# Keys projected in two halves, last context products cut by query tile, and the sums over w2 moved ahead of the FFN, in an attention and FFN kernel on eight cores

## The chip, the cores and the metric

The kernel runs on the 8 cores of one Trainium2 chip. Each core has its own TensorE (matmuls, PE in the profile), VectorE (DVE), ScalarE (ACT), GpSimd (POOL) and SyncE (SP, which issues the DMAs here), its own SBUF and eight PSUM banks. The time of a run is the device time in microseconds (us) of the slowest core. The cores do not talk to each other.

## The reference, cut to what matters

```
# 4 sequences, S = 512, D = 256, 16 heads of 16, F = 1024
q = heads(layernorm(x) @ Wq.T + bq)
k, v = heads(ctx @ Wk.T + bk), heads(ctx @ Wv.T + bv)
scores = q k.T / 4, kept where |i - j| <= 64, softmax
x = x + (softmax @ v) @ Wo.T + bo
h = gelu(layernorm(x) @ (a1 * sign(w1)).T + b1)      # a1: mean |w1| of a row
x = x + h @ (a2 * sign(w2)).T + b2                   # a2: mean |w2| of a row
```

Weights of the FFN are their signs, times one factor for each output row. So the kernel multiplies by signs and scales afterwards; the factors `alpha1` (8 columns of 128) and `alpha2` (2 columns of 128) are sums of absolute values over the input dimension.

## The kernel before, in words

A core takes one half of one sequence: 256 queries (two tiles of 128) and the 320 keys that they can see. Each engine runs its own list of instructions in the order written, and semaphores tie the lists together. Nothing is reordered by a planner: the order in the file is the order on each engine.

The parts in time:

- **Loads.** SP issues, in this order, x, `first` (ctx, 2 x 320 columns, and the first half of Wk), `second` (first half of Wq, small tables, all biases), wv0, `rest`, bo, w1, w2, wo.
- **Head.** DVE and POOL work out the layernorm of x, PE turns it (L654). PE then projects the first 128 key rows (`project(... wk0 ...)`, L659, two matmuls of 320 columns), the queries (L663), and half of the values (L665, a product into bank 7). ACT adds the bias to the keys (`add_bias`, L357) and to the queries (L358). From the keys, DVE (L419, three heads of a unit) and POOL (L248, one) make `k_diag`, keys laid out block by block with zeros for the other heads. PE's `scores(0)` waits for both, for the queries, and then fills six PSUM banks.
- **Middle.** PE goes on with the second key rows (L669), the other half of the value product (L670), the shifts by the maximum (`shift`, L590, a matmul that subtracts it and waits for DVE's `max_diag`), the second queries (L674), and `scores(1)` (L677), which also waits for POOL's four `k_diag` blocks. ACT takes the exponentials.
- **Context.** There are four units of four heads: 0 and 1 belong to the first 128 columns (m = 0), 2 and 3 to the second (m = 1). `context(u)` (L593 to L621) multiplies the probabilities of a unit by the values: 22 small matmuls for a unit, 10 for query tile 0 and 12 for tile 1. The profile shows two records for each, 20 and 24. For m = 1 the two tiles lie in different banks; `divide` on DVE (L449) turns a finished tile into `attn_q`, one DVE reciprocal and one multiplication.
- **Output projection.** PE turns `attn_q` (`turn_attention`, L626), ACT copies it with the bias of the values (`attn`, L372 and L376), PE multiplies by Wo (`attention_out`, L636) on top of x (`residual`, L632). Ahead of the two `divide(1, t)` DVE has, in this order, `divide(0)`, the split of x (L503, L505) and |w1| (L508).
- **Second layernorm and FFN.** DVE (L402, L404, L408, L413) and POOL (L242, L244) work out the layernorm. Meanwhile PE sums |w1| (`total_size`, L643, 8 matmuls, 16 records). Then PE turns both tiles (L719, L712) and runs the FFN, `hidden` (L733) and `ffn_out` (L748), each value split into a high and a low part. POOL adds up |w1| for `alpha1` (L322); after the layernorm it adds up |w2| (L325 on 512 columns, L327 on 256), and PE sums the two columns of `alpha2` behind `hidden(3)` (L761 to L763). DVE reads `alpha2` just ahead of the result (L536).

## Time and profile before

| | |
|---|---|
| median of 3 runs | 48.81 us (48.67 to 49.95) |
| profiled execution | 48.81 us; span of its slowest core (core 2) 47.1 us, so 1.7 us lie outside the span |
| spans of the cores | 46.5 to 47.1 us, granted clock 0.996 to 1.000 |
| PE | 41.2 us busy (87%), 422 matmul records |
| PEld (weight loads) | 32.7 us (69%) |
| DVE, ACT, POOL | 29.8, 22.6 and 22.2 us |
| chain that ended last | PE 69%, DVE 9%, DMA 7%, POOL 3%, issue 3%, ACT 1% |

Busy times of engines overlap and do not add up to the span. The chain of waits is followed back from the last instruction; a piece of it is time that something ended last in. Records of matmuls overlap, so the chain's own pieces show what a group of matmuls costs in a row, while the timeline shows each from start to end.

### The profile page before, as it was taken

The numbers are of one execution on the slowest core, as the hardware profiler recorded it, in microseconds if no ns is written. First come the engines' busy times: TensorE is split into PE (matmuls) and PEld (weight loads), VectorE is DVE, ScalarE is ACT, GpSimd is POOL, SyncE is SP. The second block draws the span as 40 slices with busy tenths as digits, with TensorE's granted clock in tenths as the row PEclk, the third lists the DMA queues.
The fourth block names the chain that finished last, engine by engine and source line by source line (L and its number), as shares of the span: only waits on it lengthen the run. The fifth ranks groups of instructions, "written<-read, shape, count | busy, mean of one in ns | idle before, by whom it ended". The sixth has DMA issues, their size and how long they took to land.

```text
span 47.1 us, 1098 instructions; the slowest of 8 cores (46.5 to 47.1 us)
## 1 busy us (share of the span) xinstructions
PE 41.2 (87%) x422; PEld 32.7 (69%) x422; DVE 29.8 (63%) x79; ACT 22.6 (48%) x42; POOL 22.2 (47%) x49
## 2 busy tenths in 40 slices
PE   0999839949999979999999999999999999999500
PEld 0532227809977749975868877889976999999300
DVE  2843773180899970699994599614698099994700
ACT  3900003440003789980919994049319999840000
POOL 4983563188400887779216000990799006060000
PEclk9999999999999999999999999999999999999998
DMA  0299886599989500000000000000000000000041
GB/s 0 77 317 209 209 235 211 157 293 348 362 341 350 200 28 14 0 0 0 0 0 7 14 0 0 0 7 0 14 0 0 0 0 0 0 0 0 0 165 57
DMA packets 1589, 4.25 MB, mean 90 GB/s; under 512 B 176, under 2 KB 816, under 8 KB 1328
## 3 DMA queue, kind: packets, MB, share of 16 engines
q1 hardware_dynamic: 1584, 4.19, 28.0%
q8 instruction: 3, 0.05, 0.4%
q14 instruction: 2, 0.02, 0.1%
HBM read 3.93 MB, written 0.26 MB: 89 GB/s over the span
## 4 chain that ended last, share of the span: by engine, by line
PE 69%; DVE 9%; DMA 7%; POOL 3%; issue 3%; ACT 1%; DVEq 0%; POOLq 0%; ACTq 0%
PE bank L602 14%; PE bank L571 11%; PE bank L552 11%; PE bank L733 9%; DMA x_in<-x 7%; PE bank L748 7%; PE bank L590 5%; PE bank L636 3%; DVE k_diag L419 3%; POOL rstd L244 2%; DVE norm L413 2%; DVE stats L402 2%; DVE y L541 2%; PE bank L654 2%; PE bank L578 2%
## 5 line engine op out<-in xcount | busy, mean ns | idle before, releaser
L432 DVE TRANSPOSE_TENSOR_REDUCE part_max<-bank 128x16 f32<-128x512 f32 (+2 forms) x12 | 6.3, 567 | 3.2 <-PE bank L578 3.2
L571 PEld LDWEIGHTS bank<-q_t,k_diag 64*128 64x128 f32 x80 | 5.6, 187 | 1.6 <-ACT q_t L352 1.1
L602 PE MATMUL bank<-v_ones,probs 128*64 128x68 f32 (+1 forms) x176 | 6.6, 229 | 0.0
L571 PE MATMUL bank<-q_t,k_diag 64*128 64x160 f32 (+4 forms) x80 | 5.8, 279 | 0.9 <-DVE k_diag L419 0.6
L341 ACT ACTIVATE probs<-bank 128x512 f32<-128x512 f32 (+2 forms) x12 | 5.1, 499 | 2.6 <-PE bank L590 2.6
L602 PEld LDWEIGHTS bank<-v_ones,probs 128*64 128x64 f32 (+1 forms) x176 | 5.4, 127 | 1.3 <-issue 0.6
L548 PE MATMUL bank<-ones 128*128 128x512 f32 (+1 forms) x6 | 4.6, 946 | 1.1 <-DVE ones L463 1.1
L248 POOL TENSOR_SCALAR k_diag<-k_t,second 128x320 f32<-128x320 f32 x5 | 2.8, 571 | 4.9 <-ACT k_t L352 4.9
L389 ACT ACTIVATE hid<-bank,second,alpha 128x256 f32<-128x256 f32 x8 | 4.1, 570 | 0.4 <-PE bank L733 0.4
L346 ACT ACTIVATE sign<-w 128x1024 fp32r<-128x1024 f32 x4 | 4.2, 1061 | 0.0
L322 POOL TENSOR_TENSOR size<-abs 128x1024 f32<-128x1024 f32 x1 | 2.4, 2362 | 4.0 <-DVE abs L508 4.0
L548 PEld LDWEIGHTS bank<-ones 128*128 128x128 f32 x6 | 1.8, 328 | 3.2 <-issue 2.1
L748 PE MATMUL bank<-hid_lo,sign 128*128 128x256 f32 x16 | 3.9, 282 | 0.0
L748 PE MATMUL bank<-hid_hi,sign 128*128 128x256 f32 x16 | 3.9, 280 | 0.0
L196 POOL COPY v_ones<-v_t 32x320 f32<-32x320 f32 x6 | 2.8, 462 | 2.4 <-DVE v_t L426 2.2
L352 ACT ACTIVATE k_t<-bank,second 128x320 f32<-128x320 f32 x2 | 1.1, 528 | 5.8 <-PE bank L552 5.8
L191 DVE TENSOR_TENSOR hid_lo<-hid,hid_hi 128x256 fp32r<-128x256 f32 x6 | 3.4, 569 | 0.2
L590 PE MATMUL bank<-max_diag,quad_ones 128*128 128x512 f32 (+1 forms) x12 | 3.4, 387 | 0.0
L191 POOL TENSOR_TENSOR hid_lo<-hid,hid_hi 128x256 fp32r<-128x256 f32 x2 | 1.5, 737 | 3.9 <-DVE hid_hi L530 3.9
L733 PE MATMUL bank<-n_hi,sign 128*128 128x256 f32 x16 | 3.2, 290 | 0.0
L733 PE MATMUL bank<-n_lo,sign 128*128 128x256 f32 x16 | 3.0, 282 | 0.0
L748 PEld LDWEIGHTS bank<-hid_hi,sign 128*128 128x128 f32 x16 | 3.0, 189 | 0.0
(94 smaller groups left out, 84.4 us busy)
## 6 DMA issues: line engine op xcount, KB each, us to landing
w<-w_t SPq DMA_DIRECT2D x2, 1024.0 KB, 11.4
first<-ctx_wk SPq DMA_DIRECT2D x1, 448.0 KB, 4.4
rest<-w_rest SPq DMA_DIRECT2D x1, 384.0 KB, 7.3
x_in<-x SPq DMA_DIRECT2D x1, 256.0 KB, 3.5
wo<-wo_t SPq DMA_DIRECT2D x1, 256.0 KB, 12.7
y_out<-y SPq DMA_DIRECT2D x2, 128.0 KB, 1.9
second<-wq_tables SPq DMA_DIRECT2D x1, 186.0 KB, 5.1
wv<-wv_t SPq DMA_DIRECT2D x1, 128.0 KB, 5.8
```

What stands on the lines that cost most here:

```text
L191: return eng.tensor_tensor(lo, whole, hi.bitcast(F32), ALU.subtract)
L341: act.activation(probs[:, u, 2 * NQ * n + a:2 * NQ * n + b], score_bank(u, n)[:, a:b], ACT.Exp, scale=SCALE).then_inc(probs_ready, 1)
L346: act.activation(dst.rearrange("p a b -> p (a b)")[:, width * half:width * (half + 1)], w.rearrange("p a b -> p (a b)")[:, width * half:wi ...
L389: act.activation(hid[:, n, :], bank[hidden_bank[n % RING]][:, 0:NQ], ACT.Gelu, bias=b1[:, n:n + 1], scale=alpha1[:, n:n + 1]).then_inc(hid ...
L432: own.mark(dve.tensor_reduce(top[:, (2 * NQ * n + a) // KB:(2 * NQ * n + b) // KB], score_bank(u, n)[:, a:b].rearrange("p (a b) -> p a b", ...
L548: pe.matmul(bank[spare_bank][:, 0:n], ones[:, :], part(ones[:, :], [0, n // P], [1, P]), start=True, stop=True)
L552: return pe.matmul(to, w[:, c, :], src[:, c, :], start=(c == 0), stop=(c == C - 1))
L571: pe.matmul(score_bank(u, n)[:, at + KB * i0:at + KB * i1], k_diag[rows, m, j, :], q_t[rows, m, KB * i0:KB * i1], start=(k == 0), stop=Fal ...
L590: pe.matmul(to, quad_ones[:, :], top, start=False, stop=True, skip_group_check=True).then_inc(shifted, 1)
L602: return pe.matmul(to[q0 % P:q0 % P + width, at + ROW * side:at + ROW * (side + 1)], probs[:, u, slot + q0:slot + q0 + width], v_ones[:, u ...
L733: ins = pe.matmul(bank[hidden_bank[n % RING]][:, 0:NQ], sign1[:, c, P * n:P * (n + 1)], (n2_hi, n2_lo)[h][:, c, :], start=(h == 0 and c == 0),
L748: ins = pe.matmul(bank[ffn_bank[c]][:, 0:NQ], sign2[:, n, P * c:P * (c + 1)], (hid_hi, hid_lo)[h][:, n, :], start=(n == 0 and h == 0), sto ...
```

## The change

Four things are written differently.

- **Load.** `first` is laid out flat and loaded by two DMAs with a semaphore each: the first holds ctx columns 0 to 159 of both chunks and wk0 (128 x 576), the second ctx columns 160 to 319 (128 x 320). SP has one DMA more to issue, ahead of `second`, wv0 and all others. Products over all 320 columns read ctx in two runs.
- **First keys.** They are projected as two halves of 160 columns, in banks 6 and 7; ACT adds the bias to each half, DVE and POOL make `k_diag` of each half (six DVE instructions for three, two on POOL for one). The first value product, which also writes bank 7, waits for the second half's bias. The second value product moves from behind the second keys to just ahead of `scores(1)`.
- **Context.** `context(u, tiles)` takes the tiles to do. The order of the tail on PE is new (below), and `divide(1, t)` waits for `context_made` 3 + t.
- **Sums over w2.** POOL's two adds (now L327, L329) stand ahead of the adds over w1; PE's two matmuls stand directly behind the eight over w1; both results lie in bank 6, and DVE reads both ahead of the FFN, `alpha2` first.

```diff
+SPLIT = C * (NK // 2 + P)
...
-        norm1_bank, k_bank, q_bank, v_bank = (3, 4), 6, (5, 6), 7
+        norm1_bank, k_bank, q_bank, v_bank = (3, 4), (6, 7), (5, 6), 7
...
-        proj_bank, alpha1_bank, alpha2_bank = (0, 3), 6, 7
+        proj_bank, alpha_bank = (0, 3), 6
...
-            sp.dma_start(first[:, :, :], ctx_wk).then_inc(first_loaded, 16)
+            for h, (a, b) in enumerate(((0, SPLIT), (SPLIT, C * PACK))):
+                sp.dma_start(first[:, a:b], ctx_wk[:, a:b]).then_inc(first_loaded[h], 16)
             sp.dma_start(second[:, :], wq_tables).then_inc(second_loaded, 16)
             sp.dma_start(wv0[:, :, :], wv_t).then_inc(wv0_loaded, 16)
...
-            pool.wait_ge(k_ready, 1)
-            key_block(0, HU - 1).then_inc(k_diag_pool, 1)
+            for h in range(2):
+                pool.wait_ge(k_ready, h + 1)
+                i = key_block(0, HU - 1, NJ // 2 * h, NJ // 2 * (h + 1))
+            i.then_inc(k_diag_pool, 1)
...
             values(1, range(HU // 2, HU))
+            own.mark(pool.tensor_tensor(abs2[:, 0:2 * D], abs2[:, 0:2 * D], abs2[:, 2 * D:4 * D], ALU.add))
+            own.wait()
+            pool.tensor_tensor(size2[:, :], abs2[:, 0:D], abs2[:, D:2 * D], ALU.add).then_inc(size2_ready, 1)
             pool.wait_ge(abs1_ready, 1)
             pool.tensor_tensor(size1[:, :], abs1[:, 0, :], abs1[:, 1, :], ALU.add).then_inc(size1_ready, 1)
             rstds(stats2_ready, rstd2_ready, mv2, rstd2)
-            own.wait()
-            own.mark(pool.tensor_tensor(abs2[:, 0:2 * D], abs2[:, 0:2 * D], abs2[:, 2 * D:4 * D], ALU.add))
-            own.wait()
-            pool.tensor_tensor(size2[:, :], abs2[:, 0:D], abs2[:, D:2 * D], ALU.add).then_inc(size2_ready, 1)
             for n in LO_ON_POOL:
                 pool.wait_ge(hid_hi_ready, n + 1)
...
-            add_bias(k_t[:, 0, :], bank[k_bank][:, 0:NK], bk[:, 0:1], k_made, 1, k_ready)
+            for h in range(2):
+                add_bias(k_t[:, 0, NK // 2 * h:NK // 2 * (h + 1)], bank[k_bank[h]][:, 0:NK // 2], bk[:, 0:1],
+                         k_made, h + 1, k_ready)
             add_bias(q_t[:, 0, :], bank[q_bank[0]][:, 0:NQ], bq[:, 0:1], q_made, 1, q0_ready)
-            add_bias(k_t[:, 1, :], bank[k_bank][:, 0:NK], bk[:, 1:2], k_made, 2, k_ready)
+            add_bias(k_t[:, 1, :], bank[k_bank[0]][:, 0:NK], bk[:, 1:2], k_made, 3, k_ready)
...
-                dve.wait_ge(k_ready, 1)
-                for p in heads:
-                    i = dve.tensor_scalar(k_diag[:, 0, :, KB * p:KB * (p + 1)],
-                                          k_t[:, 0, :].rearrange("r (j k) -> r j k", k=KB),
-                                          head_mask[:, p:p + 1], None, ALU.mult)
+                for h in range(2):
+                    dve.wait_ge(k_ready, h + 1)
+                    for p in heads:
+                        i = dve.tensor_scalar(k_diag[:, 0, NJ // 2 * h:NJ // 2 * (h + 1), KB * p:KB * (p + 1)],
+                                              k_t[:, 0, NK // 2 * h:NK // 2 * (h + 1)].rearrange(
+                                                  "r (j k) -> r j k", k=KB),
+                                              head_mask[:, p:p + 1], None, ALU.mult)
                 i.then_inc(k_diag_dve, 1)
...
-                dve.wait_ge(context_made, 4 + t)
+                dve.wait_ge(context_made, 3 + t)
                 divide(1, t, 1)
...
             dve.wait_ge(alpha1_made, 1)
-            dve.tensor_scalar(alpha1[:, :], bank[alpha1_bank][:, 0:FC], 1.0 / D, None,
+            dve.wait_ge(alpha2_made, 1)
+            alpha2_read = own.mark(dve.tensor_scalar(alpha2[:, :], bank[alpha_bank][:, FC:FC + C], 1.0 / F, None,
+                                                     ALU.mult))
+            own.wait()
+            dve.tensor_scalar(alpha1[:, :], bank[alpha_bank][:, 0:FC], 1.0 / D, None,
                               ALU.mult).then_inc(alpha1_ready, 1)
...
-                for tiles in ((0, 1),) if m == 0 else ((0,), (1,)):
-                    for n in range(BANKS):
-                        pe.wait_ge(probs_ready, BANKS * u + n + 1)
-                        for b, j in FULL[n]:
-                            if b // 2 in tiles:
-                                group = b % 2 if m == 0 else b
-                                tile(b, j, None, group not in seen and side == 0)
-                                seen.add(group)
-                    for b, j in EDGE:
+                for n in range(BANKS):
+                    pe.wait_ge(probs_ready, BANKS * u + n + 1)
+                    for b, j in FULL[n]:
                         if b // 2 in tiles:
-                            ins = tile(b, j, int(j > 2 * b))
-                    if m == 0 or side == 1 or tiles == (1,):
-                        ins.then_inc(context_made, 1)
+                            group = b % 2 if m == 0 else b
+                            tile(b, j, None, group not in seen and side == 0)
+                            seen.add(group)
+                for b, j in EDGE:
+                    if b // 2 in tiles:
+                        ins = tile(b, j, int(j > 2 * b))
+                if m == 0 or side == 1:
+                    ins.then_inc(context_made, 1)
...
-            pe.wait_ge(first_loaded, 16)
-            project(bank[k_bank][:, 0:NK], wk0, ctx_in, k_made)
+            for h in range(2):
+                pe.wait_ge(first_loaded[h], 16)
+                project(bank[k_bank[h]][:, 0:NK // 2], wk0, [ctx_half[h][:, c, :] for c in range(C)], k_made)
             pe.wait_ge(second_loaded, 16)
             pe.wait_ge(norm1_t_act, 1)
             pe.wait_ge(norm1_t_dve, 1)
-            project(bank[q_bank[0]][:, 0:NQ], wq0, norm1_t, q_made)
+            project(bank[q_bank[0]][:, 0:NQ], wq0, norm1_in, q_made)
             pe.wait_ge(wv0_loaded, 16)
+            pe.wait_ge(k_ready, 2)
             product(bank[v_bank][:, 0:NK], wv[0], ctx_in, 0)
             pe.wait_ge(q0_ready, 1)
             scores(0)
             pe.wait_ge(rest_loaded, 16)
-            project(bank[k_bank][:, 0:NK], wk1, ctx_in, k_made)
-            product(bank[v_bank][:, 0:NK], wv[0], ctx_in, 1).then_inc(v_made, 1)
+            project(bank[k_bank[0]][:, 0:NK], wk1, ctx_in, k_made)
             pe.wait_ge(quads_made, 1)
             shift(0)
-            pe.wait_ge(k_ready, 2)
-            project(bank[q_bank[1]][:, 0:NQ], wq1, norm1_t, q_made)
+            pe.wait_ge(k_ready, 3)
+            project(bank[q_bank[1]][:, 0:NQ], wq1, norm1_in, q_made)
             shift(1)
+            product(bank[v_bank][:, 0:NK], wv[0], ctx_in, 1).then_inc(v_made, 1)
             pe.wait_ge(q1_ready, 1)
             scores(1)
...
-            context(2)
+            context(2, [0])
+            context(3, [0])
             turn_attention(0, 0)
             turn_attention(0, 1)
-            context(3)
+            context(2, [1])
             pe.wait_ge(x_split, 1)
             pe.wait_ge(ident_r_ready, 1)
+            residual(0)
+            turn_attention(1, 0)
             pe.wait_ge(wo_loaded, 16)
             pe.wait_ge(attn_ready, 1)
-            residual(0)
             attention_out(0, 0)
-            turn_attention(1, 0)
+            context(3, [1])
+            pe.wait_ge(attn_ready, 2)
+            attention_out(0, 1)
             residual(1)
+            attention_out(1, 0)
             turn_attention(1, 1)
-            attention_out(1, 0)
-            for t in range(TT):
-                pe.wait_ge(attn_ready, 2 + t)
-                attention_out(t, 1)
+            pe.wait_ge(attn_ready, 3)
+            attention_out(1, 1)
             pe.wait_ge(size1_ready, 1)
             for n in range(FC):
-                total_size(size1, alpha1_bank, n, alpha1_made, FC - 1, P)
+                total_size(size1, n, 0, alpha1_made, FC - 1, P)
+            pe.wait_ge(size2_ready, 1)
+            for n in range(C):
+                total_size(size2, n, FC, alpha2_made, C - 1, 1)
...
-            pe.wait_ge(size2_ready, 1)
-            for n in range(C):
-                total_size(size2, alpha2_bank, n, alpha2_made, C - 1, 1)
```

PE's list of the tail before, from the turn of the first half's attention to the sums over w1 (L602 are context products, here those of unit 3; L626 turns, L632 is x, L636 is Wo):

```order
L626 MATMUL bank<-ident,attn_q 128x128 [waits attn_q_ready] x2
...
L602 MATMUL bank<-v_ones,probs 32x68 x4
L632 MATMUL bank<-x_hi,ident_r 128x256 [waits wo_loaded,attn_ready,ident_r_ready,x_split]
L632 MATMUL bank<-x_lo,ident_r 128x256
L636 MATMUL bank<-wo,attn 128x256
L626 MATMUL bank<-ident,attn_q 128x128 [waits attn_q_ready]
L632 MATMUL bank<-x_hi,ident_r 128x256
L632 MATMUL bank<-x_lo,ident_r 128x256
L626 MATMUL bank<-ident,attn_q 128x128 [waits attn_q_ready]
L636 MATMUL bank<-wo,attn 128x256
L636 MATMUL bank<-wo,attn 128x256 [waits attn_ready] x2
L643 MATMUL bank<-ones,size 128x128 [waits size1_ready]
```

All products of units 2 and 3 stand ahead of the first use of `attn_q` of the second half. PE's list in the changed kernel, from the first matmul on x (L646) to the sums (L657); L640 turns, L650 is Wo, L617 are the products of unit 3 for tile 1:

```order
L646 MATMUL bank<-x_hi,ident_r 128x256 [waits ident_r_ready,x_split]
L646 MATMUL bank<-x_lo,ident_r 128x256
L640 MATMUL bank<-ident,attn_q 128x128 [waits attn_q_ready]
L650 MATMUL bank<-wo,attn 128x256 [waits attn_ready,wo_loaded]
...
L617 MATMUL bank<-v_ones,probs 32x68 x4
L650 MATMUL bank<-wo,attn 128x256 [waits attn_ready]
L646 MATMUL bank<-x_hi,ident_r 128x256
L646 MATMUL bank<-x_lo,ident_r 128x256
L650 MATMUL bank<-wo,attn 128x256
L640 MATMUL bank<-ident,attn_q 128x128 [waits attn_q_ready]
L650 MATMUL bank<-wo,attn 128x256 [waits attn_ready]
L657 MATMUL bank<-ones,size 128x128 [waits size1_ready]
```

The turn of tile 0 now stands ahead of the last 12 context products (those of unit 3 for tile 1), and the turn of tile 1 directly ahead of the Wo product that needs it.

POOL's list in the changed kernel, from the adds over w2 (L324, L327, L329) and the values (L199) to the second layernorm (L246):

```order
L324 TENSOR_TENSOR abs<-abs 128x1024 [waits abs2_ready,v_ready]
L199 COPY v_ones<-v_t 32x20x16 [waits v_turned,pool_done]
L199 COPY v_ones<-v_t 32x20x16
L327 TENSOR_TENSOR abs<-abs 128x512 [waits v_ready]
L329 TENSOR_TENSOR size<-abs 128x256 [waits pool_done]
L331 TENSOR_TENSOR size<-abs 128x1024 [waits abs1_ready]
L246 TENSOR_TENSOR rstd<-mv,eps 128x1 [waits stats2_ready]
```

L327 and L329 stood behind the second layernorm before; now they follow the values at once.

## Rows read from the trace of the kernel before

**Rows 1.** Chain of waits, head: start us, us, what.

```profile
7.46 1.09 PE bank L552 x4
9.28 1.19 DVE k_diag L419 x3
```

**Rows 2.** Timeline, head, ACT: start us, us, instruction, idle before it.

```profile
8.64 0.53 ACT L352 ACTIVATE k_t<-bank,second 128x320 f32<-128x320 f32 x1 [0.87 <-PE bank L552]
9.44 0.47 ACT L352 ACTIVATE q_t<-bank,second 128x256 f32<-128x256 f32 x1 [0.27 <-PE bank L552]
```

**Rows 3.** Instructions of line 419: duration ns min/median/max, first and last start.

```profile
L419 DVE TENSOR_SCALAR k_diag<-k_t,second x3: 368/389/584, 9.3 to 10.1; 128x320 f32<-128x320 f32 x3
```

**Rows 4.** Groups by form, DVE: busy us, mean ns of one.

```profile
L530 DVE CAST hid_hi<-hid 128x256 fp32r<-128x256 f32 x8 | 2.1, 286 | 1.1 <-ACT hid L389 1.1
L503 DVE CAST x_hi<-x_bo 128x512 fp32r<-128x512 f32 x1 | 0.4, 416 | 0.0
```

**Rows 5.** Timeline of core 3 (span 47.0 us), SP and PE, head.

```profile
2.17 0.43 SPq L223 DMA_DIRECT2D wv<-wv_t  x1
9.71 0.81 PE L552 MATMUL bank<-first,wv 128*128 128x320 f32 x2 [0.40 <-DMA wv<-wv_t]
```

**Rows 6.** Chain of waits, middle, and timeline of DVE and POOL there.

```profile
17.32 0.29 issue
14.43 0.42 DVE L444 TENSOR_TENSOR max_diag<-second,bank 128x256 fp32r<-128x256 f32 x1
15.45 2.06 POOL L248 TENSOR_SCALAR k_diag<-k_t,second 128x320 f32<-128x320 f32 x4 [3.13 <-ACT k_t L352]
```

**Rows 7.** Chain of waits, from the context products to the FFN.

```profile
22.62 1.47 PE bank L602 x44
...
28.42 1.75 PE bank L602 x44
30.18 0.43 PE bank L632 x2
...
31.39 0.11 PE bank L626
31.50 0.88 PE bank L636 x4
...
34.66 0.44 PE bank L719 x2
35.10 0.22 PE bank L712 x2
...
38.03 0.34 PE bank L643 x4
```

**Rows 8.** Timeline, tail: POOL, DVE, ACT and PE.

```profile
24.48 1.02 POOL L196 COPY v_ones<-v_t 32x320 f32<-32x320 f32 x2 [1.85 <-DVE v_t L426]
27.06 0.42 DVE L503 CAST x_hi<-x_bo 128x512 fp32r<-128x512 f32 x1
28.11 1.22 DVE L508 TENSOR_SCALAR abs<-w 128x2048 uint32<-128x2048 uint32 x1
29.59 0.29 DVE L457 TENSOR_TENSOR attn_q<-bank,inv 128x128 f32<-128x128 f32 x1
31.18 0.72 ACT L376 ACTIVATE attn<-bank,second 128x128 f32<-128x128 f32 x2 [2.25 <-PE bank L626]
31.23 0.27 PE L626 MATMUL bank<-ident,attn_q 128*128 128x128 f32 x1
```

**Rows 9.** Timeline, POOL: the adds over w2.

```profile
34.44 1.27 POOL L325 TENSOR_TENSOR abs<-abs 128x512 f32<-128x512 f32 x1
35.79 0.74 POOL L327 TENSOR_TENSOR size<-abs 128x256 f32<-128x256 f32 x1
```

**Rows 10.** Instructions of line 191: duration ns min/median/max, first and last start.

```profile
L191 DVE TENSOR_TENSOR hid_lo<-hid,hid_hi x6: 424/426/861, 37.9 to 42.5; 128x256 fp32r<-128x256 f32 x6
L191 POOL TENSOR_TENSOR hid_lo<-hid,hid_hi x2: 732/737/742, 39.2 to 41.2; 128x256 fp32r<-128x256 f32 x2
```

More of the change, by code:

```diff
@@ L308, in _ @@
                                ALU.add).then_inc(x_bo_ready, 1)
-            pool.wait_ge(k_ready, 2)
+            pool.wait_ge(k_ready, 3)
             for p in range(HU):
@@ L533, in _ @@
                     hid_low(dve, n).then_inc(hid_lo_dve, 1)
-            dve.wait_ge(alpha2_made, 1)
-            own.mark(dve.tensor_scalar(alpha2[:, :], bank[alpha2_bank][:, 0:C], 1.0 / F, None, ALU.mult))
-            own.wait()
+            own.wait(alpha2_read)
             for c in range(C):
@@ L551, in product @@
             def product(to, w, src, c):
-                return pe.matmul(to, w[:, c, :], src[:, c, :], start=(c == 0), stop=(c == C - 1))
+                return pe.matmul(to, w[:, c, :], src[c], start=(c == 0), stop=(c == C - 1))
+            ctx_in = [part(first[:, SPLIT // C * c:], [SPLIT + (NK // 2 - SPLIT // C) * c, 2], [1, NK // 2])
+                      for c in range(C)]
+            norm1_in = [norm1_t[:, c, :] for c in range(C)]
             def project(to, w, src, made):
@@ L591, in shift, with context @@
                               skip_group_check=True).then_inc(shifted, 1)
-            def context(u):
+            def context(u, tiles=range(TT)):
                 m, side = u // 2, u % 2
```

26 lines of the change are left out of this document (15 added, 11 removed).

## The prediction

> **What bounds the kernel now.** I read the chain of waits first. From the start of the scores, just after the last `k_diag` ends at 10.47 us [rows 1], to the last FFN product it is TensorE (PE) nearly throughout: the reader is to see that its pieces follow one another without a hole but for one of 0.29 us [rows 6] and the layernorm ahead of the FFN. So what PE has to do, and each wait put in front of it, goes straight into the time. The head is bound by something else: after the keys are projected [rows 1], ACT adds the bias [rows 2], DVE makes three `k_diag` in a row, 1.19 us [rows 1], and only then do the scores start. Then I read the timeline of the tail on all engines, because there PE's new order meets results that come from DVE and ACT. The sum is made against the profiled execution, 48.81 us, which is also the median of the runs. A measurement of this kernel can tell about 2%, that is 1.0 us.
>
> **Head: first keys in halves.** PE work is the same, two matmuls of 160 columns twice: half of 1.09 us after 7.46 [rows 1] is 8.0, where ACT is free. ACT took 0.53 for 320 columns and 0.47 for 256 [rows 2], 0.9 ns a column, so 0.38 for 160: half 0 has its bias at 8.46 instead of all at 9.17, half 1 at 9.0. DVE now runs six instructions for three. A DVE cast takes 286 ns on 256 elements and 416 on 512 [rows 4], so half the elements take off a third, not a half. Three took 1.19, a step of 0.40; the first was slowed (584 ns against 368 and 389 [rows 3]) while POOL made its own block beside it, and this meeting now comes once or twice. Six at 0.22 to 0.27, plus 0.2 for each meeting, are 1.6 to 1.8 us from 8.57 on: done at 10.2 to 10.4 against 10.47. Gain 0.1 to 0.3, taken 0.2. It can be no more than 0.5, since the queries are ready only at 9.91 [rows 2] and their projection is not earlier.
>
> The split load gains nothing where the first halves wait for the turned x, as on this core: the keys' projection followed the turn without a wait for a load. It costs one more DMA issue, 0.43 us on SP's queue [rows 5], for `second`, wv0 and all behind. On core 3, nearly as long as core 2, the first value product waited for wv0 until 9.71 and ran to 10.5 [rows 5], and the scores started behind it. Such a core gains nothing and may lose up to 0.5. In the forecast I leave the landings as they are (the bytes ahead of wv0 are the same); the late landing is a rival.
>
> **Middle.** The second value product (0.55 for 320 columns, half of 1.09) leaves its place ahead of the first shift. There PE would now wait for DVE's `max_diag`, done at 14.85 [rows 6], 1.34 after the scores end, where the keys alone take 1.2: a wait of 0.1, so the shift starts 0.4 earlier. The product then stands ahead of `scores(1)`, where PE idled 0.29 because POOL's four key blocks were done only at 17.51 [rows 6]. By addition (shift 0.55, queries 0.89, a wait under 0.1, shift 0.55, product 0.55) PE reaches `scores(1)` at 17.6, as before: worth 0 (bounds 0 and +0.2). The values are turned on DVE some 0.4 later, ahead of the next scores; were they needed sooner, that 0.4 would be paid.
>
> **Tail: three places.** Times here are before the head's gain.
>
> 1. *Turn of tile 0.* Through the first residual everything ended at 30.61 [rows 7]. The new list has 24 of the context records behind it; at 1.75 us for 44 [rows 7] that is 0.96, so PE is there at 29.65. But DVE finishes that tile's `attn_q` only at 29.88 [rows 8]: its context is now done at about 27.9, yet in DVE's list x and |w1| (28.11, 1.22 us [rows 8]) stand ahead of the division and are not moved. PE waits, and the turn from a stop takes 0.27 [rows 8] instead of the 0.11 it costs in a row [rows 7]. PE ends it at 30.19 instead of 29.76: **+0.43** (bounds 0.3 and 0.5). This wait was hidden by the 24 records before.
> 2. *POOL beside DVE.* The values on POOL end at 25.50 [rows 8]; the adds over w2, 1.27 and 0.74 us [rows 9], follow at once, to 27.55. DVE's cast of x starts at 27.06 [rows 8], in the middle of the second. The trace shows two such meetings. DVE's `hid_lo` takes 424 ns, but 861 when POOL's own (737 ns) is under way [rows 10]; DVE's `k_diag`, like the cast an instruction with one input tile, was stretched by 0.2 [rows 3]. Everything to the wait of place 1 is a chain on DVE, so it adds in full. I take **+0.2**, by the nearer of the two (bounds 0 and 0.45). By the Trainium skill (SBUF — State Buffer, "Who interferes with whom") the cast, if it runs in a two-port mode, would be fully blocked until POOL's add is over, which would make this term 0.45; the first row agrees with it, the second less.
> 3. *Turn of tile 1.* Before, ACT's copy of it (0.36, half of 0.72 [rows 8]) ran beside three other Wo and residual pieces. Now the Wo product that needs it comes directly behind: hop 0.04, copy 0.36, hop 0.04, and about 0.2 to fill PE again (transposes take 0.44 from a stop, 0.22 in a row [rows 7]): **+0.6** (bounds 0.4 and 0.7). Waits of `divide(1, 1)` are covered by the residual and a Wo product.
>
> **Boundary to the FFN.** Before, the last Wo product ended at 32.82 (31.50 + 0.88, and 0.44 for the last two records [rows 7]) and the transposes of the layernorm began at 34.66: 1.84, of which the sums over w1 fill, say, 1.8. That delay was just covered. After, PE does both sums, 1.8 + 0.34 [rows 7], and the layernorm (DVE takes both tiles' statistics before it normalizes either, so it too counts from the last Wo product, 1.84) is ready first: +0.30. Behind the sums the transposes run in a row: −0.22. The 0.34 goes away behind `hidden(3)`, where PE was the bound: −0.34. Net **−0.26** (bounds −0.34 and −0.2). DVE's read of `alpha2`, now ahead of `alpha1`, lies beside eight FFN matmuls and costs nothing; without that cover it would cost 0.2.
>
> **Sum:** −0.2 + 0 + 0.43 + 0.2 + 0.6 − 0.26 = +0.77, so 48.81 + 0.77 = 49.6 us. The tail's first tile does reach the layernorm earlier, but its partner does not, and the sums behind it are in PE's list.
>
> **Rivals.**
>
> - *The pair is held for the whole instruction.* Only the cast matters: it starts when POOL's add ends, and everything behind moves by 0.45 instead of 0.2: 49.6 + 0.25 = 49.85 us. For it speaks `hid_lo` [rows 10], against it that `k_diag` was stretched by 0.2 and not by POOL's whole instruction [rows 3]. Chance 13%. This is how the page of the Trainium skill named above has it.
> - *Late loads (slower side).* The added issue delays wv0 and `second` on a core where they were already late, as core 3. From the point where wv0 lands after the queries are projected plus the `k_diag` time, that is 9.7 there, each delay goes into the scores: up to 0.43, and the 0.2 gain is lost: 49.6 + 0.63 = 50.2 us. For it: core 3's wait [rows 5]. Against: a transfer that is late by its bytes, not by its issue, doesn't move. Chance 15%.
> - *Gain side.* The head gets its full 0.5 and the context products of units 2 and 3, cut by tile, run at the rate of unit 0 (1.47 for 44 records against 1.75 [rows 7]), 0.5 over both, while place 1 closes up to 0.2 and place 3 stays: 48.81 − 0.5 − 0.5 + 0.2 + 0.6 − 0.26 = 48.35 us. Against it: nothing in the new order changes which column groups follow one another inside a tile, and an earlier PE waits longer at place 1. Chance 12%.
> - *It all cancels.* The waits of places 1 and 3 are at their low bounds and the cast is not held: 48.81 − 0.3 + 0.3 + 0 + 0.4 − 0.3 = 48.9 us. Chance 10%.
>
> **The numbers.** The forecast keeps 50%, at 49.6 us. Above 49.8 (2%) lie the late loads, two thirds of the first rival and some 3 in 10 of the forecast's own spread (the bounds of places 1 to 3): 38%. Below 47.8 lies half of the gain side: 6%. Within 2%: 56%. The range of 8 in 10 is 48.5 to 50.2: it leaves out most of the gain side below (about 1 in 10) and the part of the late loads above their price (another).
>
> **What would show it.** The scores on core 2 start 0.1 to 0.3 earlier after six `k_diag`; PE goes without a stop into `scores(1)`; an idle time of PE ahead of the turn of tile 0, released by DVE's `attn_q`, 0.3 to 0.8; the cast of x longer than 0.42; an idle time of 0.4 to 0.5 ahead of the last Wo product, released by ACT's `attn`; no idle time ahead of the transposes; FFN pieces without the 0.34. The prediction is wrong if the waits at places 1 and 3 are not there, or if the scores start over 0.4 earlier, or later than before.

## The result, and the profile after

The changed kernel took 50.22 us (median of 4 runs, 50.05 to 51.26). The kernel before, run beside it, took 48.74 us (48.52 to 49.95). The ratio is 1.031, with a 95% interval of 1.025 to 1.037: **slower**, by 1.5 us, where +0.77 us was forecast. The prediction is wrong: it gave 56% to a time within 2% and 38% to a slower one, the time lies just outside its range of 48.5 to 50.2 us, and the effect was nearly twice the forecast. In some executions of every kernel here, the kernel before too, a core has a late head (by 1 to 1.5 us) or the cores of a die have a lower granted clock, and a difference is read from cores and executions that show neither.

The page of the changed kernel's profiled execution (50.05 us; the slowest core is core 3):

```profile
span 48.3 us, 1114 instructions; the slowest of 8 cores (47.9 to 48.3 us)
PE 42.2 (87%) x426; PEld 33.1 (69%) x426; DVE 31.2 (64%) x82; ACT 22.7 (47%) x43; POOL 22.1 (46%) x50
PE 64%; DVE 18%; DMA 6%; issue 4%; POOL 2%; ACT 1%; DVEq 0%; POOLq 0%
```

The last line gives the shares of the chain that ended last. DVE's share has doubled (9% before) and PE's has fallen from 69% to 64%. PE is busy for 1.0 us more; the rest is PE waiting, and mostly for DVE.

**Where the 1.5 us came from.** I cut each core's timeline at five first instructions of PE: the first `scores(0)`, the first `scores(1)`, the first of `context(0)`, the first transpose ahead of the FFN, the first of `hidden`. Each number below is the median over the 8 cores of one profiled execution. From the first scores on, they agree between the cores within 0.03 us.

| stage, us | before | after | difference |
|---|---|---|---|
| first normalization (L413, L420) to scores(0) | 4.52 | 4.55 | +0.03 |
| scores(0) to scores(1) | 7.04 | 7.24 | +0.20 |
| scores(1) to context(0) | 4.94 | 4.96 | +0.02 |
| context(0) to the transposes | 12.11 | 13.96 | +1.85 |
| transposes to hidden | 1.24 | 1.20 | −0.04 |
| hidden to the last FFN product | 8.25 | 7.91 | −0.34 |
| from scores(0) on | 33.58 | 35.27 | +1.69 |

The chain of waits of the changed kernel in the head and middle (start, us, what):

```profile
9.68 0.58 issue
...
14.13 0.43 DVE max_diag L453
...
14.70 0.80 PE bank L605 x3
15.50 0.89 PE bank L563 x4
16.39 0.62 PE bank L605 x3
17.01 0.56 PE bank L563 x2
```

The 0.58 of "issue" ends at the first scores. The timeline has what they waited for, the six half `k_diag`, of which the last ends at 10.16:

```profile
8.34 1.81 DVE L427 TENSOR_SCALAR k_diag<-k_t,second 128x160 f32<-128x160 f32 x6 [0.79 <-ACT k_t L357]
```

DVE's `max_diag` now stands in the chain: before, PE reached the first shift after the value product, when `max_diag` was done. The first shift starts from a stop (PE was idle ahead of it) and takes 0.80 here; both shifts of unit 0 and 1 took 0.55 to 0.56 in the chain of the kernel before. The second shift waits for DVE's second `max_diag`. The timelines show it, before (core 2) and after (core 3):

```profile
16.01 0.42 DVE L444 TENSOR_TENSOR max_diag<-second,bank 128x256 fp32r<-128x256 f32 x1
16.49 0.83 PE L590 MATMUL bank<-max_diag,quad_ones 128*128 128x512 f32 x3
```

```profile
15.72 0.42 DVE L453 TENSOR_TENSOR max_diag<-second,bank 128x256 fp32r<-128x256 f32 x1
16.19 0.82 PE L605 MATMUL bank<-max_diag,quad_ones 128*128 128x512 f32 x3
```

In both kernels, on all eight cores, that `max_diag` ends 5.87 to 5.88 us after the start of the first scores, the second shift starts 0.05 behind it, and it ends 6.74 to 6.76 us after the start of the scores. So the product taken out from ahead of the shifts bought nothing there. PE leaves the second shift at 17.01, and the moved value product (0.56) fills the place of the old idle 0.29 [rows 6] and overfills it.

The same chain in the tail:

```profile
26.26 0.27 DVE inv L462
...
27.04 0.83 DVE x_hi L512
...
27.90 0.69 DVE x_lo L514
28.59 1.14 DVE abs L517
...
29.88 0.30 DVE attn_q L466
...
30.23 0.33 PE bank L640
30.56 0.44 PE bank L650 x2
31.00 0.88 PE bank L617 x24
31.88 0.63 PE bank L650 x2
...
33.32 0.38 ACT attn L383
...
33.74 0.70 PE bank L650 x2
34.44 2.13 PE bank L657 x20
```

For 4 us, from 26.26 to 30.18, the chain is DVE's list: the division of the first half (units 0 and 1), the two parts of x, |w1|, and only then the division that PE waits for. Before, this stretch of the chain was all PE, in a row from the context products to the output products. Then come three things: the turn takes 0.33 (0.11 in a row [rows 7]); the output product behind the context products takes 0.63 (an output product in a row takes 0.43 to 0.44); and ACT's copy stands bare ahead of the last output product, which takes 0.70.

The timeline of the changed kernel has the stretched cast and the idle times (in brackets, with what ended them):

```profile
26.86 0.73 POOL L329 TENSOR_TENSOR size<-abs 128x256 f32<-128x256 f32 x1
26.96 0.91 DVE L512 CAST x_hi<-x_bo 128x512 fp32r<-128x512 f32 x1
30.23 0.33 PE L640 MATMUL bank<-ident,attn_q 128*128 128x128 f32 x1 [0.60 <-DVE attn_q L466]
33.74 0.70 PE L650 MATMUL bank<-wo,attn 128*128 128x256 f32 x2 [0.46 <-ACT attn L383]
```

The cast took 0.42 before [rows 8] and takes 0.91 now: it starts 0.1 behind POOL's add and ends at 27.87, 0.28 after that add has ended at 27.59.

### The profile page after: what moved, and what is told of

It reads as the page before. It is cut to its first block, busy times and chain, and to the rows that moved or that the text cites. A ratio compares the mean times of both kernels' runs of the same rounds, so it can differ in the third digit from the quotient of the medians.

```text
span 48.3 us, 1114 instructions; the slowest of 8 cores (47.9 to 48.3 us)
## 1 busy us (share of the span) xinstructions
PE 42.2 (87%) x426; PEld 33.1 (69%) x426; DVE 31.2 (64%) x82; ACT 22.7 (47%) x43; POOL 22.1 (46%) x50
## 4 chain that ended last, share of the span: by engine, by line
PE 64%; DVE 18%; DMA 6%; issue 4%; POOL 2%; ACT 1%; DVEq 0%; POOLq 0%
PE bank L563 11%; PE bank L755 8%; PE bank L617 8%; PE bank L586 8%; PE bank L770 7%; PE bank L605 6%; DMA x_in<-x 6%; PE bank L650 5%; DVE part_max L441 4%; PE bank L657 4%; DVE abs L517 2%; PE bank L668 2%; DVE y L552 2%; DVE x_hi L512 2%; DVE attn_q L466 2%
## 5 line engine op out<-in xcount | busy, mean ns | idle before, releaser
L617 PE MATMUL bank<-v_ones,probs 128*64 128x68 f32 (+1 forms) x176 | 6.7, 229 | 0.0
L617 PEld LDWEIGHTS bank<-v_ones,probs 128*64 128x64 f32 (+1 forms) x176 | 5.4, 128 | 1.6 <-issue 0.9
L199 POOL COPY v_ones<-v_t 32x320 f32<-32x320 f32 x6 | 2.8, 461 | 2.6 <-DVE v_t L435 2.4
L357 ACT ACTIVATE k_t<-bank,second 128x160 f32<-128x160 f32 (+1 forms) x3 | 1.3, 438 | 5.5 <-PE bank L563 5.4
L252 POOL TENSOR_SCALAR k_diag<-k_t,second 128x320 f32<-128x320 f32 (+1 forms) x6 | 2.9, 488 | 1.3 <-ACT k_t L357 1.1
L605 PEld LDWEIGHTS bank<-max_diag,quad_ones 128*128 128x128 f32 x12 | 1.9, 188 | 1.7 <-DVE max_diag L453 0.7
```

The source lines that it names most:

```text
L605: pe.matmul(to, quad_ones[:, :], top, start=False, stop=True, skip_group_check=True).then_inc(shifted, 1)
L617: return pe.matmul(to[q0 % P:q0 % P + width, at + ROW * side:at + ROW * (side + 1)], probs[:, u, slot + q0:slot + q0 + width], v_ones[:, u ...
```

## The experiments

All of them are whole runs of a kernel, beside the kernel before. e13 to e15 ran on another chip than the rest. The ratio compares the time of the slowest core. "Spans" is the difference of the mean core spans, read as said above (good to 0.05 to 0.1). "Stages" is the difference of the traces from scores(0) to the last FFN product, the median over the cores; the cores so read agree there within 0.08 us in one run, and the changed kernel's two profiled executions, on two chips, within 0.02. It holds nothing of the head.

| run | what | ratio (95%) | spans, us against before | stages, us against before |
|---|---|---|---|---|
| e1_head | head alone | 1.019 (1.004 to 1.034) | −0.07 | +0.01 |
| e2_middle | middle alone | 1.028 (1.015 to 1.041) | +0.23 | +0.23 |
| e3_tail | tail alone | 1.043 (1.034 to 1.051) | +1.08 | +1.06 |
| e4_sums | sums over w2 alone | 1.015 (1.004 to 1.025) | −0.27 | −0.26 |
| e5_after_again | the changed kernel | 1.028 (1.011 to 1.045) | +1.59 | +1.71 |
| e6_div_first | it, division first | 1.014 (1.004 to 1.024) | +0.73 | +0.87 |
| e7_adds_later | it, w2's adds later | 1.019 (1.011 to 1.028) | +1.17 | +1.23 |
| e8_turn_earlier | it, turn earlier | none | +1.23 | +1.29 |
| e9_load_only | two loads alone | 0.995 (0.981 to 1.009) | −0.06 | 0.00 |
| e10_all_three | it, e6 + e7 + e8 | none | +0.96 | +1.01 |
| e11_best1 | sums + k_diag on DVE | 0.996 (0.982 to 1.010) | −0.28 | −0.30 |
| e12_best2 | the same + head | none | −0.39 | −0.30 |
| e13_div_turn | it, e6 + e8 | 1.031 (1.023 to 1.038) | +0.57 | +0.48 |
| e14_div_turn_middle | the same, middle undone | 1.027 (1.020 to 1.033) | +0.26 | +0.23 |
| e15_head_sums | head + sums | 1.005 (0.999 to 1.011) | −0.19 | −0.26 |

"none" stands where too few executions were left for a ratio. Ratio and spans differ widely for e1, e2, e4, e13 and e14: a ratio rests on the slowest of 8 cores in two to six executions, so a single core decides it. Where the two differ I go by spans and stages, and no verdict below rests on a ratio.

### The four parts, one at a time

**e1_head.** The kernel before with the two loads, the first keys and their `k_diag` by halves.

```diff
-            sp.dma_start(first[:, :, :], ctx_wk).then_inc(first_loaded, 16)
+            for h, (a, b) in enumerate(((0, SPLIT), (SPLIT, C * PACK))):
+                sp.dma_start(first[:, a:b], ctx_wk[:, a:b]).then_inc(first_loaded[h], 16)
...
```

> The kernel before with the head of the change alone: load in two, first keys, their bias and their k_diag in halves; the rest as before. In the profile of the changed kernel six half k_diag took 1.81 us on DVE, where three whole ones took 1.18, so DVE starts 0.65 earlier and ends at nearly the same place. Theory A (the tail costs it all, the halves gain nothing): 0 +- 0.1 us against before. Rival B (the prediction's own step: half instructions take two thirds): 0.2 us faster. Rival C (the added load delays the biases and wv0): 0.3 to 0.5 us slower.

Measured: −0.07 us, as theory A had it. The six half instructions took 1.81 us on seven of the eight cores (1.88 on the other), 0.30 each.

**e2_middle.** The kernel before with the second value product moved.

```diff
-            product(bank[v_bank][:, 0:NK], wv[0], ctx_in, 1).then_inc(v_made, 1)
...
             shift(1)
+            product(bank[v_bank][:, 0:NK], wv[0], ctx_in, 1).then_inc(v_made, 1)
```

> The kernel before with one move: the second value product from behind the second keys to just ahead of scores(1). Theory A: it fills 0.29 us of idle PE there and makes a wait of 0.1 to 0.2 ahead of the first shift, 0 +- 0.15 us. Rival: the values turned 0.4 us later hold POOL's copies beside DVE's maxima, 0.2 us slower.

Measured: +0.23 us, by spans and stages alike. The middle's cost is its own and needs no other part. Theory A (0 ± 0.15) missed; the rival's 0.2 is near, but its reason does not hold: 0.20 of the loss is there when scores(1) starts, and on core 0 the values are turned (17.55 to 18.06) well before the maxima of those scores begin (18.83).

**e3_tail.** The kernel before with the new order of the tail.

```diff
-            context(2)
+            context(2, [0])
+            context(3, [0])
...
-            context(3)
+            context(2, [1])
```

> The kernel before with the new order of contexts, turns and Wo products alone; the sums over w2 stay behind hidden(3). Theory A: the turn of tile 0 waits for DVE (0.43), the Wo product behind the turn of tile 1 waits for ACT's copy (0.7), Wo behind context products costs 0.1 to 0.2 more; POOL's adds are not beside DVE's cast; sum +1.2 to +1.4 us. Rival (the layernorm of tile 0, which starts earlier, gives some back): under +0.8 us.

Measured: +1.08 us, where 1.2 to 1.4 was expected. With its cast at 0.35 in the chain, it has the wait for DVE, ACT's bare copy and the slow output product. It also has a gain that the sum had no term for, the one that the rival names: behind the last output product at 33.28, sums (1.78) and transposes follow without a stop, and `hidden` starts 2.93 us later, where the kernel before needs 3.08 (32.82 to 35.90). The chain of the kernel before (core 2), then the timeline of this run (core 5), show why:

```profile
32.40 0.45 DVE stats L402
...
34.06 0.56 DVE norm L413
```

```profile
33.32 0.43 DVE L402 BATCH_NORM_STATS2 stats<-bank 128x6 f32<-128x256 f32 x1 [1.29 <-PE bank L635]
...
34.09 0.54 DVE L413 TENSOR_SCALAR norm<-bank,mv,rstd 128x256 f32<-128x256 f32 x1
```

Before, the chain into the FFN began with tile 0's statistics, right behind tile 0's last output product, and went through POOL; `norm` started 1.24 us behind tile 1's last product (32.82). With the tail's new order tile 0's statistics are long done, `norm` waits only for DVE's statistics of tile 1, and it starts 0.81 us behind that product.

**e4_sums.** The kernel before with the sums over w2 ahead of the FFN.

```diff
+            own.mark(pool.tensor_tensor(abs2[:, 0:2 * D], abs2[:, 0:2 * D], abs2[:, 2 * D:4 * D], ALU.add))
+            own.wait()
+            pool.tensor_tensor(size2[:, :], abs2[:, 0:D], abs2[:, D:2 * D], ALU.add).then_inc(size2_ready, 1)
             pool.wait_ge(abs1_ready, 1)
...
```

> The kernel before with the sums over w2 alone moved ahead of the FFN, on POOL, PE and DVE. Theory A: PE's 0.34 us moves from a place where PE is the bound to one where it covers the layernorm's delay, transposes then run without a stop: 0.26 us faster. POOL's adds hold DVE's cast of x by 0.45 us, but the turn of tile 0 has 1 us of slack in the old order, so that costs nothing. Rival (the pair of engines costs here too): 0.2 us slower.

Measured: −0.27 us. DVE's cast of x took 0.89 to 0.91 us on all eight cores of this run (0.42 before), and it cost nothing, because in the old order nothing in the chain waits for it. The four parts come to +0.97 by spans and +1.04 by stages; the changed kernel has +1.5 to +1.7. So 0.5 to 0.7 us belong to no part alone.

### What the parts do to each other

**e5_after_again.** The changed kernel once more, beside the next three.

> The changed kernel again, on the chip of the next three, as their base: +1.4 us against before, in the time and in the median of the undisturbed cores' spans.

Measured: +1.59 us.

**e6_div_first.** The changed kernel with tile 0's division ahead of |w1| on DVE.

```diff
+            dve.wait_ge(context_made, 3)
+            divide(1, 0, 1)
             dve.wait_ge(w1_loaded, 16)
             dve.tensor_scalar(abs1[:, :, :].bitcast(U32), w1[:, :, :].bitcast(U32), 0x7FFFFFFF, None,
...
-            for t in range(TT):
-                dve.wait_ge(context_made, 3 + t)
-                divide(1, t, 1)
+            dve.wait_ge(context_made, 4)
+            divide(1, 1, 1)
```

> The changed kernel with one move on DVE: |w1| behind the division of tile 0 instead of ahead of it (the division of tile 1 stays last). Theory A: DVE's work in front of that division was PE's wait at the turn of tile 0 (0.60 us idle, and the turn's start from a stop, 0.9 in all, the held cast among it), so 0.9 us faster than the changed kernel. Rival (the wait only moves on, to the sums over w1, whose adds on POOL now start later): 0.3 us faster or less.

Measured: −0.86 us against the changed kernel by spans, −0.84 by stages. The wait of place 1 was this list's order, and the stretched cast was paid only because it stood in it. The timeline of this run (core 4) still has the cast beside POOL's add, unpaid:

```profile
28.00 0.73 POOL L329 TENSOR_TENSOR size<-abs 128x256 f32<-128x256 f32 x1
28.11 0.90 DVE L512 CAST x_hi<-x_bo 128x512 fp32r<-128x512 f32 x1
```

**e7_adds_later.** The changed kernel with POOL's addition of |w1| ahead of the two additions over w2, so that POOL stands idle when DVE casts.

```diff
+            pool.wait_ge(abs1_ready, 1)
+            pool.tensor_tensor(size1[:, :], abs1[:, 0, :], abs1[:, 1, :], ALU.add).then_inc(size1_ready, 1)
             own.mark(pool.tensor_tensor(abs2[:, 0:2 * D], abs2[:, 0:2 * D], abs2[:, 2 * D:4 * D], ALU.add))
...
-            pool.wait_ge(abs1_ready, 1)
-            pool.tensor_tensor(size1[:, :], abs1[:, 0, :], abs1[:, 1, :], ALU.add).then_inc(size1_ready, 1)
```

> The changed kernel with POOL's two adds over w2 behind the add over w1, so that they are not beside DVE's cast of x. Theory A (the cast, 0.91 us beside POOL's add, is held for the add's whole rest): the cast takes 0.42 again, and since all up to the turn of tile 0 is a chain on DVE, 0.45 to 0.5 us faster than the changed kernel. Rival (held by 0.2 at most, the rest of the wait was |w1|): 0.2 us faster.

Measured: −0.42 us by spans, −0.48 by stages, and the cast is back at its old time (timeline of this run, core 6; 0.42 on all eight cores):

```profile
28.14 0.42 DVE L512 CAST x_hi<-x_bo 128x512 fp32r<-128x512 f32 x1
```

From the context products to the layernorm, DVE's other instructions took as long as in the changed kernel, so the cast was stretched by 0.49 and this went to the end in full.

**e8_turn_earlier.** The changed kernel with tile 1's turn ahead of the output product.

```diff
             residual(1)
-            attention_out(1, 0)
             turn_attention(1, 1)
+            attention_out(1, 0)
```

> The changed kernel with PE's turn of tile 1 ahead of the Wo product of tile 1, first half, instead of behind it. Theory A: that product (0.43 us) then lies beside ACT's copy, and the wait ahead of the last Wo product shrinks by it: 0.4 us faster than the changed kernel. Rival (the turn then waits for DVE's division of tile 1): 0.1 us faster or less.

Measured: −0.36 us by spans, −0.42 by stages. ACT's copy was a wait of 0.46, and one output product hides it; the last output product still takes 0.70, as from a stop.

**e9_load_only.** The kernel before with two loads for one.

```diff
-            pe.wait_ge(first_loaded, 16)
+            for h in range(2):
+                pe.wait_ge(first_loaded[h], 16)
...
```

> The kernel before with the first stripe of ctx loaded by two transfers of half the columns each, and nothing else changed: the keys are still projected in one product over the whole stripe, so they wait for both halves. My theory, that the head of the changed kernel lost its gain to six half instructions on VectorE and not to the transfers, expects 0.0 us against the kernel before (between -0.1 and +0.1). The rival of late loads, that the added issue delays what is behind it on its queue, expects +0.3 to +0.5 us.

Measured: −0.06 us, stages 0.00: the added issue costs nothing on the mean of the cores, and the late loads are out as the cause. In the changed kernel's profile PE waits for no load in the head of any core.

**e10_all_three.** The edits of e6, e7 and e8 together.

> The changed kernel with the three edits to its tail together: the sum of absolute values of the first piece behind the division of tile 0, the size sum on POOL ahead of the two additions of w2, and tile 1's turn ahead of the first output product. My theory expects -1.3 us against the changed kernel (-0.86 of the division, whose place holds the POOL additions too once the cast is no longer beside them, and -0.4 of the turn), so +0.2 to +0.4 us against the kernel before: what is then left is the middle's +0.23 and the output product's slow start. If the three were independent and simply added, it would be -1.64 us and as fast as the kernel before; a rival in which the longer tail came from the two context products of different shape themselves would leave +1 us against the kernel before.

Measured: +0.96 us against before, where +0.2 to +0.4 was expected. A miss, of my own making. The chain of this run (core 5):

```profile
29.59 2.36 POOL size L328
31.95 1.24 POOL abs L329
...
33.26 0.73 POOL size L331
33.98 0.16 POOL rstd L246
```

POOL's additions over w2 stood behind the one of |w1|, which waits for DVE's |w1|, now later. Three additions in a row, 4.4 us, then delay the layernorm's `rstd`, which is behind them in POOL's list. The edit of e7 is good only where the edit of e6 is not made. The rival's +1 us came true as a number, but not by its reason: e13, with the same context products, has half of it.

**e13_div_turn.** e6 and e8 without e7.

> The changed kernel with two edits to its tail: the sum of absolute values of the first piece behind the division of tile 0, and tile 1's turn ahead of the first output product; POOL's order as in the changed kernel. If the two costs are separate, as my theory has it, -1.25 us against the changed kernel (-0.86 and -0.36 to -0.4), which is +0.2 to +0.4 us against the kernel before. If the turn's wait only shows because the division is late, the two overlap: about -0.9 us against the changed kernel, +0.6 to +0.7 against the kernel before.

**e14_div_turn_middle.** The same, and the value product back in its old place.

> The kernel of the run before this one with the middle undone as well: the second product of the values ahead of the first shift, where it stood before the change. My theory expects 0.2 to 0.25 us less than that run (the middle alone cost +0.23), so within 0.15 us of the kernel before on either side. If the middle's stop was hidden by something later once the head is by halves, the two runs are equal within 0.1 us.

Measured: e13 +0.57 by spans and +0.48 by stages against before. By stages that is −1.23 against the changed kernel, and −0.84 and −0.42 make −1.26: **the two waits are separate costs and add**. (The spans say −1.0, which is nearer to the rival's −0.9; they are good to 0.1 only.) e14 came out at +0.26, −0.25 by stages against e13, which is the middle's cost again; I had expected within 0.15 of the kernel before. What is left is slow output products in the tail, in the chain of e14 (core 2):

```profile
29.38 0.43 PE bank L651 x2
29.81 0.88 PE bank L618 x24
30.69 0.63 PE bank L651 x2
...
31.68 0.43 PE bank L651 x2
...
32.14 0.70 PE bank L651 x2
```

Four output products of one kind: 0.43 behind matmuls of their own shape, 0.63 behind the small context products, 0.70 from a stop. The two slow ones are 0.47 us. The two stages of e14's tail are (12.73 + 1.20) − (12.11 + 1.24) = 0.58 longer than before; 0.10 of it lies behind the last output product (3.18 to `hidden`, 3.08 before), and 0.48 ahead of it.

### Towards a better version

**e11_best1.** The sums part, and one of POOL's four second `k_diag` on DVE.

```diff
             unit_max(1)
+            dve.wait_ge(k_ready, 2)
+            dve.tensor_scalar(k_diag[:, 1, :, KB * (HU - 1):KB * HU],
```

> The kernel before with the sums over w2 ahead of the FFN alone (worth -0.27 us by its own run) and, besides, the fourth head's k_diag of the second keys made by VectorE behind its second maximum instead of by POOL, which takes aim at the 0.29 us in which TensorE stands idle ahead of the second scores. My theory expects -0.4 to -0.5 us against the kernel before. If VectorE's added instruction is waited for in POOL's place, -0.27 us is left; if it delays the exponentials' sums behind it, -0.1 us.

**e12_best2.** The same with the head part.

> The kernel of the run before this one with the changed kernel's head as well (ctx in two halves, the first keys projected and turned into k_diag by halves). The head was worth -0.07 us alone, so my theory expects -0.45 to -0.6 us against the kernel before, and within 0.1 us of the run without it. If the six half instructions push VectorE's added k_diag behind the time at which TensorE wants it, it is 0.1 to 0.3 us slower than the run without the head.

**e15_head_sums.** Head and sums alone.

> The kernel before with the changed kernel's head and its sums over w2 ahead of the FFN, and nothing of its middle or tail. The two were worth -0.07 and -0.27 us by their own runs, so if they add, -0.34 us against the kernel before (-0.25 to -0.45). The same with VectorE's added k_diag measured -0.39 us; if that instruction was worth something, this run is 0.1 to 0.2 us slower than it, and my theory after its trace (idle time gone, the scores behind it as much longer) expects no difference over 0.1 us.

Measured: −0.28, −0.39 and −0.19 us by spans, −0.30, −0.30 and −0.26 by stages. e11 and e12 fell short of the −0.4 and more that was expected. The idle 0.29 ahead of scores(1) was indeed cut to 0.07, yet it bought only 0.04: scores(0) to scores(1) went from 7.04 to 6.83, and the next stage from 4.94 to 5.11. The first chain is e11's (core 6), the second e4's (core 6), which has all four blocks on POOL:

```profile
16.88 0.07 issue
16.95 1.39 PE bank L575 x13
```

```profile
16.83 0.29 issue
17.12 1.28 PE bank L572 x13
```

The next wait took the gain. `scores(1)` writes into banks that units 0 and 1 still hold, and waits for ACT's exponential of each (`pe.wait_ge(probs_ready, BANKS * (u - 2) + n + 1)`). For unit 3 the first of these is ACT's fourth exponential, here in the timelines of e11 and e4 (core 6):

```profile
16.59 0.60 ACT L340 ACTIVATE probs<-bank 128x512 f32<-128x512 f32 x1 [0.16 <-PE bank L594]
```

```profile
16.55 0.60 ACT L340 ACTIVATE probs<-bank 128x512 f32<-128x512 f32 x1 [0.16 <-PE bank L591]
```

It ends 7.06 to 7.09 us after the start of scores(0) on every core of the kernel before, e4, e15, e11 and e12; a score record starts 0.05 behind it in all of them, and the last score ends at 10.06 to 10.08. So POOL's four blocks were not the only bound of scores(1), and `k_diag` on DVE is worth 0.04 by stages (e11 against e4, e12 against e15; the spans have 0.2 for the second pair and 0.01 for the first). The wait is read from the traces, and no run moved the exponential. All three versions are ahead of the kernel before by spans and stages, by 0.4 us at best. That is under 1%, and no ratio shows it, so I call none of them faster.

## Why the prediction was wrong, point by point

- **Head, −0.2 forecast: −0.03 to −0.07.** The step that failed is the price of a half instruction. I took 0.22 to 0.27 from the casts [rows 4], another instruction; `k_diag` at half size costs 0.30, three quarters of its 0.40, so the six (1.81) end as late as the three did, though they start earlier. The 0.2 for each meeting with POOL's block was not there either (a half takes 0.38 beside it and 0.37 without), and the two errors partly cancel (1.81 is at the upper end of the 1.6 to 1.8 forecast, which leaves a gain of 0.1 and not 0.2). The first scores stand 4.49 to 4.50 behind the first normalization on the four cores of the changed kernel whose head had no other delay (the others 4.59 to 4.98), and 4.52 to 4.53 on six cores before. The queries' limit of 0.5 was never near. That the split load would cost nothing was right (e9).
- **Middle, 0 forecast: +0.22.** The failed step is the sum of pieces up to the product, which has PE end the second shift at 17.05 (17.6 less 0.55), 0.27 earlier than before. The wait for the first `max_diag` was there, as written, but the first shift took 0.80 and not 0.55, and, what decides, the second shift waits for the second `max_diag`, which ends 5.88 us after the start of the scores in both kernels; the prediction had "a wait under 0.1" there and did not work it out from DVE's list. So PE reached the product no earlier than it had reached its idle time before, and paid 0.56 against 0.29; of these 0.27, 0.22 arrive at the context products.
- **Place 1 and 2, +0.43 and +0.2 forecast: 0.82 together.** The wait was where the text put it, behind DVE's x and |w1|: 0.60 idle and 0.33 for a turn that costs 0.11 in a row. Of it, 0.49 is the cast (e7), which leaves 0.33 for place 1, inside its bounds. Place 2 failed in size: I chose 0.2 by the row I called nearer (`k_diag` [rows 3]), and the 0.49 lies even above the upper bound of 0.45. The other row [rows 10], where the instruction was held by about POOL's time, was the nearer one. The Trainium skill (SBUF — State Buffer, "Who interferes with whom") states that when a DVE instruction in a two-port mode meets one of GpSimd, the first to issue holds the ports that they share for its whole length and the other is fully blocked. The trace agrees in the main: POOL's add and the cast were both under way for 0.63 us (26.96 to 27.59), and the cast lost 0.49. As a rival this had 13%, at 49.85 us; on its own it would still have fallen short by 0.4.
- **Place 3, +0.6 forecast: 0.71.** Mechanism right: 0.45 of wait and 0.26 more for the product. That is 0.01 above its bounds.
- **Not in the sum: 0.19.** The output product behind the first 24 records of tile 1 costs 0.63 instead of 0.44. I had priced the pieces of PE's new order as if their order did not matter. Why the change of shape costs this was not tried.
- **Boundary, −0.26 forecast: −0.25 in the changed kernel.** The size is right (last output product to `hidden` 3.08 before, 3.19 after, and −0.36 in the FFN's chain), but one step under it is not: the text has the layernorm count "from the last Wo product, 1.84". Before, it counted from tile 0's, and with the new order `norm` starts 0.43 sooner behind the last product (e3). In the changed kernel that made no difference, because 2.13 of sums cover either delay. But e3 shows that the term is no constant: with the new tail the delay was 2.93 before the sums were added, so beside the tail the sums were worth only −0.08 to −0.10. That, 0.17, and the cast, 0.49, are what the four single parts lack.

The sum with the measured sizes: −0.03 + 0.22 + 0.82 + 0.71 + 0.19 − 0.25 = +1.66 us, or +1.69 without the head, against +1.69 in the stages and +1.5 to +1.6 in the runs. The signs of the big terms were right. The steps that failed are the middle, put at nothing (0.22), the cast's stretch (0.49 for 0.2), the half `k_diag` (0.30 for 0.22 to 0.27), the output product behind context products, which had no term (0.19), and the size of place 3 (0.71 for 0.6). The rival of late loads gave the nearest number for a reason that did not hold, the gain side's faster context products were hardly there (24 records at 0.88, where 44 at 1.75 would make 0.95), and nothing cancelled. Most of what the text had said the trace would show is there: the two idle times of PE, released by `attn_q` (0.60) and `attn` (0.46), the longer cast, no stop into `scores(1)` and none ahead of the transposes. The scores that were to start 0.1 to 0.3 earlier are not.

## What to carry to other kernels

When work is cut so that a result is wanted sooner, look first at the list of the engine that makes the result: here the context of tile 0 was finished earlier, but its division stayed behind |w1|, for which nobody waited yet; moving it is worth 0.84 us, more than any part of the change could gain. Before idle time is filled or a product is moved away, look for the next wait behind the one that you see: here DVE's second `max_diag` and ACT's fourth exponential stood within 0.1 us of it. Price each piece at its new neighbours: in the tail, a matmul group behind a stop or behind another shape cost about 0.2 us more than in a row, three times. And compare traces by stages between fixed instructions of the bounding engine; the cores agree within 0.08 us, where the slowest of 8 cores spreads over 1 us.

## What the runs showed of the hardware

- A DVE cast of 512 elements that started 0.1 us after a POOL addition took 0.91 instead of 0.42 us, and 0.42 again with POOL idle. DVE's `k_diag` beside POOL's `k_diag` was stretched by only 0.2 [rows 3], and the first half `k_diag` of the changed kernel (core 3), which starts 0.01 behind POOL's, took 0.38 where the others took 0.37. Why one pair shares and the other is held was not tried.
- On some cores TensorE's head is nearly twice as slow while the record grants the full clock. In e4_sums core 3 and core 2 ran the same four records of the first keys (for each core the timeline row, then the window of that stretch, whose last three columns are granted clock, DMA share and GB/s):

```profile
7.53 2.34 PE L553 MATMUL bank<-first 128*128 128x320 f32 x4
7.50:9.70 2.20, 2.20 (x7) 1.40 (x6) 0.42 (x1) 0.38 (x1) 0.00 (x0) 1.00 1.09 331
```

```profile
7.17 1.24 PE L553 MATMUL bank<-first 128*128 128x320 f32 x4
7.10:8.30 1.20, 1.20 (x7) 0.88 (x6) 0.42 (x1) 0.38 (x1) 0.62 (x3) 1.00 1.08 270
```

  The span of core 3 was 48.0, that of core 2 46.5 us. The transposes ahead of it took 1.12 instead of 0.87. Its cause stays open.
